# Fourteen instead of eight early units of row block 0, and later places for the steps of sweep 2, in a two-sweep graph kernel

## The chip, the cores and the metric
The kernel runs on one core of a Trainium2 chip. The metric is the device time of one execution in microseconds; before the change it is 603.83 us (median of 3 runs, 603.67 to 604.01).

## What is computed
`adj` is 4096 x 4096, `x` and `x2` are 4096 x 128, all float32. With `ax = adj @ x` and `h = 2 ax + eps ax`, two branches (`x` and `x2`, the same `adj`) each run three layers; their outputs are merged and a layer norm gives the new `x`. Then a graph convolution with the same `adj` and a second layer norm follow:

```python
for i in range(3): h = relu(h @ W[i].T + b[i])          # per branch, W1 and W2
x = layernorm(x + concat(out1, out2) @ Wm.T + bm)
d = sum(adj, axis=1) ** -0.5
x = layernorm(x + relu((d[:, None] * adj * d[None, :]) @ x @ W))
```

## The kernel before, in words
**Tiling.** Rows and columns of `adj` are cut into 8 blocks of 512. A unit is two 128-column strips of one row block, transposed, 128 x 1024 numbers or 512 KB; a pair (row block, column block) has two units. Each number is split into a high part, which TensorE multiplies at full speed, and the rest, the low part: ScalarE writes the high part (`high1`, `high2`), VectorE the low part (`low1`, `low2`), and a product is three matmuls, high x high, low x high, high x low (`product`). `x`, `x2` and the scaled result `hs` are split in the same way. A matmul of a unit has 512 columns; a unit has two halves, so 6 matmuls for one output.

**Sweep 1** has a turn g for each row block, of 16 units. A unit of a turn is multiplied with both `x` and `x2` (12 matmuls), and, where the `hs` of its column block is known already (b < g), also with `hs` (6 more, into bank `ah`). VectorE also adds each unit into `rowacc` for the row sums (`accumulate`); `ROWACC_LAG` says how many units behind the low part this stands. In turn 0 there are also the parts of the x blocks, whose loads lie between the units in SP's queue (`load_x`, `x_high`, `x_low`); unit k of turn 0 uses x block k/2, and the parts of block k/2+1 stand at units k and k+1. In turn g the row block g-1 is finished: scaled sums, three layers per branch, degree root, merge, layer norm, and the split `hs` (`h_normalise`, `h_high`, `h_low`), at the places of `TURN_PE`, `TURN_ACT`, `TURN_DVE`. Inverse square roots are a ScalarE square root, a VectorE reciprocal and one Newton step (`square`, `times_value`, `correct`).

**Sweep 2** multiplies `hs` with the units (i, b) with b >= i, which sweep 1 could not; what sweep 1 did for row i is saved in `part`. `UNITS2` is the order, written out by row in `VISITS2`; `EXTRA` puts some units of row 0 into turn 7, behind its own. Each row has its PSUM bank (`AH2`). While sweep 2 begins, row 7 is finished at the places of `LAST_PE`, `LAST_ACT`, `LAST_DVE`. Each row i of sweep 2 then goes through the steps of `STEP_NAMES`: aggregate (bank plus `part` into `hid`, VectorE), out (product with W, TensorE), relu (ScalarE), add, stats, moments, value (plus epsilon), sqrt (ScalarE), recip, square, fix, rstd, shift, norm (ScalarE), store (GpSimd's queue).

**What sets the order.** All queues are in order and every step is written at a place. On ScalarE and VectorE the place is a step m: step m of sweep 2 first makes the high or low part of unit m, then whatever has m as its place. `LAGS` gives each place of a row's steps as a distance from the row's last unit, `LAST_*` gives those of row 7. TensorE's places count its own units. So a step that stands at ScalarE's step 28 and is used behind TensorE's unit 20 asks that ScalarE be 8 units ahead. The split parts have 12 slots in sweep 2 (4 of `a_hi`/`a_lo` and the x parts that are no longer needed, `SPLIT2`), 4 in sweep 1; raw units have 7, and SP loads into one when the low part and the accumulation of its last unit are done. Six units of sweep 2 (`PRE`) are split during turn 7.

**The tail.** The last row in the order, row 4, is computed in two halves of 256 columns, the right one last (`last_unit`, `half_product`); its steps are those of `TAIL_NAMES`, at the places of `TAIL_LAGS`, counted from the end of the units, where a step is no longer a unit but only an order. Within a step VectorE does aggregate, add, stats, root, norm of the left half, then of the right half, then the steps of the other rows. SP stores each half.

## Time and profile before

| | |
|---|---|
| median of 3 runs | 603.83 us |
| the profiled execution's own time | 603.75 us |
| its span, first to last instruction | 602.0 us |
| TensorE (matmuls) busy | 589.5 us, 98%, 2710 matmuls |
| VectorE busy | 507.5 us, 84% |
| ScalarE busy | 297.4 us, 49% |
| granted TensorE clock, mean | 0.994 |
| read from memory | 109.71 MB |

A busy TensorE is not TensorE at its peak: matmuls are pipelined, and each row's duration runs past the start of the next. The distance between starts is what a matmul costs. PE in the rows is TensorE, DVE VectorE, ACT ScalarE, SPq the DMA queue of SyncE; L551 is line 551 of the kernel before.

### The profile page before, as it was taken

To read this page: it belongs to the slowest core of one execution; us is meant where nothing else is said; L and a number is where in the kernel's file an instruction comes from. 1 tells how busy PE (TensorE), PEld (TensorE's weight loads), DVE (VectorE), ACT (ScalarE), POOL (GpSimd) and SP (SyncE) were. 2 spreads that over 40 slices of the span, in tenths; PEclk is the share of its full clock that TensorE was granted. 3 is DMA by queue.
4 is the path that set the end of the run, shared out by engine and by line. 5 is a ranking of instruction groups with operands and counts; after the bars stand their busy time and mean duration, and the time that the engine had idled before them with its cause. 6 is when DMAs were issued, how large, how long until landed. Compare 5 with 4: busy or idle time off the path is not lost.

```text
span 602.0 us, 7453 instructions
## 1 busy us (share of the span) xinstructions
PE 589.5 (98%) x2710; PEld 486.0 (81%) x2710; DVE 507.5 (84%) x825; ACT 297.4 (49%) x402; POOL 10.9 (2%) x21
## 2 busy tenths in 40 slices
PE   8999999999999999999999999999999999999994
PEld 4787788888888888888888888888888877888893
DVE  5999999989898969896968696787587965999997
ACT  6644543643363255324532363225454255778885
POOL 0000040000000000000000000000000000000001
PEclk9999999999999999999999999999999999999997
DMA  8966863544455435532542353334474555899962
GB/s 302 342 237 220 268 213 105 193 157 141 140 175 172 134 106 182 160 120 88 192 141 87 124 175 114 129 109 136 142 244 163 188 183 201 287 398 348 331 227 88
DMA packets 32996, 112.29 MB, mean 187 GB/s; under 512 B 3968, under 2 KB 4864, under 8 KB 32960
## 3 DMA queue, kind: packets, MB, share of 16 engines
q1 hardware_dynamic: 32112, 109.73, 53.7%
q0 software_dynamic: 560, 1.84, 0.8%
q8 instruction: 21, 0.34, 0.2%
q10 hardware_dynamic: 288, 0.26, 0.2%
q14 instruction: 15, 0.12, 0.1%
HBM read 109.71 MB, written 2.10 MB: 186 GB/s over the span
## 4 chain that ended last, share of the span: by engine, by line
PE 81%; DVE 11%; issue 3%; DMA 2%; SPq 1%; ACT 1%; DVEq 0%
PE sum L905 20%; PE sum L906 20%; PE sum L907 20%; PE ah L905 4%; PE ah L907 4%; PE ah L906 4%; DVE x_lo L551 4%; PE mix L945 2%; DVE a_lo L551 2%; PE mlp L936 2%; PE mlp L927 1%; PE mlp L926 1%; PE mlp L929 1%; DMA part<-x 1%; DMA raw<-adj 1%
## 5 line engine op out<-in xcount | busy, mean ns | idle before, releaser
L391 ACT ACTIVATE a_hi<-raw 128x1024 fp32r<-128x1024 f32 x155 | 163.3, 1061 | 204.9 <-PE ah L907 135.1
L551 DVE TENSOR_TENSOR a_lo<-raw,a_hi 128x1024 fp32r<-128x1024 f32 x155 | 188.8, 1222 | 58.8 <-ACT a_hi L391 58.1
L905 PE MATMUL sum<-a_hi,x_hi 128*128 128x512 f32 x512 | 202.1, 395 | 2.1 <-DVE a_lo L551 2.0
L907 PE MATMUL sum<-a_hi,x_lo 128*128 128x512 f32 x512 | 199.3, 389 | 0.0
L906 PE MATMUL sum<-a_lo,x_hi 128*128 128x512 f32 x512 | 199.3, 389 | 0.0
L568 DVE TENSOR_TENSOR rowacc<-rowacc,raw 128x1024 f32<-128x1024 f32 x120 | 146.4, 1220 | 0.1
L905 PEld LDWEIGHTS sum<-a_hi,x_hi 128*128 128x128 f32 x512 | 96.2, 188 | 24.6 <-issue 4.4
L907 PEld LDWEIGHTS sum<-a_hi,x_lo 128*128 128x128 f32 x512 | 96.1, 188 | 20.2
L906 PEld LDWEIGHTS sum<-a_lo,x_hi 128*128 128x128 f32 x512 | 96.2, 188 | 19.9 <-issue 0.7
L551 DVE TENSOR_TENSOR x_lo<-raw,x_hi 128x1024 fp32r<-128x1024 f32 x44 | 52.4, 1216 | 5.2 <-ACT x_hi L391 5.2
L391 ACT ACTIVATE x_hi<-raw 128x1024 fp32r<-128x1024 f32 x44 | 44.8, 1056 | 12.1 <-PE ah L907 6.7
L905 PE MATMUL ah<-a_hi,hs_hi 128*128 128x512 f32 x124 | 48.4, 390 | 0.0
L907 PE MATMUL ah<-a_hi,hs_lo 128*128 128x512 f32 x124 | 48.3, 389 | 0.0
L906 PE MATMUL ah<-a_lo,hs_hi 128*128 128x512 f32 x124 | 48.2, 389 | 0.0
L416 ACT ACTIVATE hid<-mlp,bias 128x512 f32<-128x512 f32 x48 | 32.7, 688 | 18.4 <-PE mlp L929 12.8
L907 PEld LDWEIGHTS ah<-a_hi,hs_lo 128*128 128x128 f32 x124 | 23.3, 188 | 4.9
L906 PEld LDWEIGHTS ah<-a_lo,hs_hi 128*128 128x128 f32 x124 | 23.3, 188 | 4.8
L905 PEld LDWEIGHTS ah<-a_hi,hs_hi 128*128 128x128 f32 x124 | 23.3, 188 | 4.8
L905 PE MATMUL sum<-x_hi,hs_hi 128*128 128x512 f32 x44 | 18.7, 426 | 0.0
L414 ACT ACTIVATE hs_hi<-mlp,bias 128x512 fp32r<-128x512 f32 x24 | 16.4, 684 | 4.6 <-PE mlp L929 4.6
L619 DVE SCALAR_TENSOR_TENSOR hs_lo<-sum,gain,hs_hi 128x512 fp32r<-128x512 f32 x12 | 8.5, 747 | 12.1 <-ACT hs_hi L406 12.1
L907 PE MATMUL sum<-x_hi,hs_lo 128*128 128x512 f32 x44 | 17.2, 390 | 0.0
(121 smaller groups left out, 562.5 us busy)
## 6 DMA issues: line engine op xcount, KB each, us to landing
raw<-adj SPq DMA_DIRECT2D x199, 512.0 KB, 3.4
res<-x SPq DMA_DIRECT2D x7, 256.0 KB, 5.6
part<-x SPq DMA_DIRECT2D x7, 256.0 KB, 7.3
out<-res POOLq DMA_DIRECT2D x7, 256.0 KB, 2.3
...
```

The source lines that it names most:

```text
L391: nc.scalar.activation(hi[:, c], slot(n), ACT.Copy).then_inc(s_hi, 1)
L414: nc.scalar.activation(hid_hi[br], mlp_bank[br][:, :], ACT.Relu, bias=bias[:, c:c + 1]).then_inc(s_hid, 1)
L416: nc.scalar.activation(hid[br][:, :], mlp_bank[br][:, :], ACT.Relu, bias=bias[:, c:c + 1]).then_inc(s_hid, 1)
L551: nc.vector.tensor_tensor(lo[:, c], slot(n), hi[:, c].bitcast(F32), ALU.subtract).then_inc(s_lo, 1)
L568: nc.vector.tensor_tensor(rowacc[:, :], rowacc[:, :], slot(AT[k]), ALU.add).then_inc(s_acc, 1)
L619: nc.vector.scalar_tensor_tensor(out=hid_lo[br], in0=sum_bank[m % 2][br][:, :], scalar=gain[:, br:br + 1], in1=hid_hi[br].bitcast(F32), op ...
L905: nc.tensor.matmul(acc[:, :], w_hi[:, wc], hi[:, ac], start=first, stop=False)
L906: nc.tensor.matmul(acc[:, :], w_hi[:, wc], lo[:, ac], start=False, stop=False)
L907: return nc.tensor.matmul(acc[:, :], w_lo[:, wc], hi[:, ac], start=False, stop=last)
L926: nc.tensor.matmul(mlp_bank[br][:, :], w_hi[:, c], hid_hi[br], start=True, stop=False)
L936: nc.tensor.matmul(mlp_bank[br][:, :], wts[:, c:c + D], hid[br][:, :], start=True, stop=True).then_inc(s_mlp, 1)
L945: mm = nc.tensor.matmul(mix_bank[:, t * D:(t + 1) * D], hid[br][:, t * P:(t + 1) * P], wts[:, W_MERGE[br]:W_MERGE[br] + D], start=(br == 0 ...
```

## The change
- `EXTRA` holds 14 units of row 0 (column blocks 0 to 6) at steps 2 to 15 of turn 7 instead of 8 at steps 4 to 11. Sweep 2 has 58 units instead of 64 and begins with row 1. The banks of the rows and of the output products change (`AH2`, `z_bank`).
- All places of sweep 2 are new (`LAGS`, `TAIL_LAGS`, `LAST_ACT`, `LAST_DVE`), most of them later relative to the unit.
- The step `value` is gone: the square root takes the variance itself with epsilon as its bias (a tile `eps_all`, set once by GpSimd), and the Newton step adds epsilon in an operation that it has anyway. `degree` writes its result straight to `dinv`, without the copy.
- Rows 0 and 7 have nothing in `part` in sweep 2 (row 7 goes on in the bank of sweep 1, `save_part` of row 7 is gone); their aggregate is a copy and is done by ScalarE (`copy_aggregate`). The bias add of row 7 is done in turn 7.
- In turn 0 the row accumulation of units 1 and 2 comes one unit later (`TURN0_LAG`; from unit 3 on the lags are the old ones). Unit 1 is loaded and split in halves like unit 0, ahead of x block 1; x block 0 is loaded whole from ScalarE's queue instead of in halves from both.

```diff
@@ -32,8 +32,8 @@
-EXTRA = {v: [(0, (v - 4) // UPC, v % UPC)] for v in range(4, 4 + 4 * UPC)}
-VISITS2 = [(0, range(4, 7)), (1, range(1, 7)), (2, range(2, 4)), (0, range(7, 8)), (2, range(4, 7)), (1, range(7, 8)), (3, range(3, 5)),
+EXTRA = {v: [(0, (v - 2) // UPC, v % UPC)] for v in range(2, UPB)}
+VISITS2 = [(1, range(1, 7)), (2, range(2, 4)), (0, range(7, 8)), (2, range(4, 7)), (1, range(7, 8)), (3, range(3, 5)),
            (7, range(7, 8)), (3, range(5, 6)), (2, range(7, 8)), (3, range(6, 8)), (5, range(5, 8)), (6, range(6, 8)),
...
@@ -43,9 +43,10 @@
 ROWS2 = sorted(range(NB), key=lambda i: LAST_OF[i])
 LAST = [LAST_OF[i] for i in ROWS2]
-AH2 = {0: 0, 1: 1, 2: 2, 3: 0, 7: 1, 5: 1, 6: 0, 4: 2}
+AH2 = {0: 0, 1: 1, 2: 2, 3: 0, 7: 3, 5: 1, 6: 0, 4: 2}
...
@@ -53,17 +54,17 @@
-STEP_NAMES = ("aggregate", "out", "relu", "add", "stats", "moments", "value", "sqrt", "recip", "square", "fix", "rstd",
-              "shift", "norm")
+STEP_NAMES = ("aggregate", "out", "relu", "add", "stats", "moments", "sqrt", "recip", "square", "fix", "rstd", "shift",
+              "norm")
 LAGS = [
-    (3, 2, 8, 9, 10, 11, 12, 14, 15, 15, 16, 18, 19, 21),
-    (4, 3, 9, 10, 11, 12, 13, 15, 15, 16, 18, 18, 19, 21),
-    (4, 3, 8, 8, 9, 10, 11, 13, 14, 15, 18, 19, 19, 23),
-    (4, 4, 8, 9, 10, 11, 14, 16, 17, 18, 19, 22, 22, 24),
-    (4, 4, 9, 11, 12, 13, 14, 15, 15, 16, 17, 18, 19, 21),
-    (4, 4, 8, 12, 13, 13, 16, 18, 19, 21, 21, 21, 22, 24),
-    (4, 4, 9, 11, 13, 15, 15, 16, 17, 17, 20, 20, 23, 23),
-    (1, 1, 6, 8, 12, 13, 11, 12, 13, 16, 18, 18, 21, 22),
+    (11, 3, 14, 14, 16, 16, 18, 18, 19, 20, 21, 22, 24),
+    (11, 3, 14, 15, 16, 17, 19, 18, 19, 20, 21, 22, 24),
+    (11, 3, 14, 15, 16, 17, 18, 18, 18, 20, 21, 22, 24),
+    (11, 4, 14, 16, 16, 17, 18, 18, 18, 19, 20, 21, 23),
+    (10, 3, 13, 14, 15, 16, 17, 17, 18, 19, 20, 21, 22),
+    (8, 3, 11, 12, 13, 14, 15, 15, 16, 17, 18, 19, 20),
+    (7, 2, 10, 11, 12, 13, 14, 14, 15, 16, 17, 18, 19),
+    (2, 2, 7, 9, 13, 14, 13, 14, 17, 19, 19, 22, 23),
 ]
...
@@ -71,14 +72,19 @@
 TAIL_LAGS = [
-    (6, 9, 13, 14, 13, 15, 16),
-    (13, 13, 15, 20, 21, 22, 22),
+    (8, 10, 16, 20, 23, 22, 23),
+    (11, 11, 21, 22, 25, 24, 26),
 ]
...
 assert all(STEP_AT[p]["norm"] <= STEP_AT[p + 1]["norm"] for p in range(NB - 2))
+assert all(STEP_AT[p]["recip"] <= STEP_AT[p + 2]["moments"] for p in range(NB - 3))
...
+WHOLE = (0, NB - 1)
+ADDED = [i for i in ROWS2 if i not in WHOLE]
+COPIED = [i for i in ROWS2 if i in WHOLE]
...
@@ -109,7 +115,8 @@
-ROWACC_LAG = {k: min(4, 1 + k // 4) if k < UPB else max(0, 4 - (k - UPB) // 2) for k in range(N1)}
+TURN0_LAG = (1, 1, 2, 2, 2, 2, 2, 2, 3, 3, 3, 3, 4, 4, 4, 4)
+ROWACC_LAG = {k: TURN0_LAG[k] if k < UPB else max(0, 4 - (k - UPB) // 2) for k in range(N1)}
 ROWACC_AFTER = {}
...
@@ -125,9 +132,9 @@
 LAST_PE = {"degree": 0, "layer0": 4, "layer1": 7, "layer2": 10, "merge": 13}
-LAST_ACT = {"sums": 5, "relu0": 9, "degree_sqrt": 9, "relu1": 10, "relu2": 10, "sqrt": 14}
-LAST_DVE = {"bm": 8, "degree_value": 9, "degree": 10, "add": 11, "stats": 12, "moments": 13, "invert": 14, "newton": 15,
-            "norm": 16, "high": 17, "low": 18}
+LAST_ACT = {"sums": 8, "relu0": 11, "degree_sqrt": 12, "relu1": 13, "relu2": 15, "sqrt": 20}
+LAST_DVE = {"degree_value": 10, "degree": 13, "add": 17, "stats": 17, "moments": 18, "invert": 20, "newton": 20,
+            "norm": 21, "high": 21, "low": 22}
...
@@ -313,14 +333,7 @@
-            for h in range(2):
-                sp.dma_start(raw[:, h * BLOCK:(h + 1) * BLOCK], adj[0][:, h * BLOCK:(h + 1) * BLOCK])\
-                  .then_inc(s_a0[h], 16)
-            sp.dma_start(piece(res, 0, 1), x1[0][:, HALF:]).then_inc(s_x0[0][1], 16)
-            sp.dma_start(piece(part, 0, 1), x2[0][:, HALF:]).then_inc(s_x0[1][1], 16)
             for n, (kind, k) in enumerate(STREAM):
-                if n == 0:
-                    continue
                 if kind == "turn":
...
@@ -331,7 +344,12 @@
                         sp.wait_ge(s_acc, acc_count(STREAM[n - RAW_SLOTS][1]))
-                sp.dma_start(slot(n), adj[source]).then_inc(s_raw[n % RAW_SLOTS], 16)
+                if n < FIRST:
+                    for h in range(2):
+                        c = slice(h * BLOCK, (h + 1) * BLOCK)
+                        sp.dma_start(slot(n)[:, c], adj[source][:, c]).then_inc(s_a0[n][h], 16)
+                else:
+                    sp.dma_start(slot(n), adj[source]).then_inc(s_raw[n % RAW_SLOTS], 16)
                 if n < UPB and n % UPC == 1 and n // UPC + 1 < NB:
...
@@ -365,18 +384,18 @@
         def _(act):
-            act.dma_start(piece(res, 0, 0), x1[0][:, :HALF]).then_inc(s_x0[0][0], 16)
-            act.dma_start(piece(part, 0, 0), x2[0][:, :HALF]).then_inc(s_x0[1][0], 16)
+            act.dma_start(cols(res, 0), x1[0]).then_inc(s_x0[0], 16)
+            act.dma_start(cols(part, 0), x2[0]).then_inc(s_x0[1], 16)
             def x_high_first(br, h):
-                act.wait_ge(s_x0[br][h], 16)
+                act.wait_ge(s_x0[br], 16)
                 nc.scalar.activation(piece(x_hi[br], 0, h), piece((res, part)[br], 0, h), ACT.Copy)\
...
-            def high_first(h):
-                act.wait_ge(s_a0[h], 16)
-                nc.scalar.activation(a_hi[:, h * BLOCK:(h + 1) * BLOCK], raw[:, h * BLOCK:(h + 1) * BLOCK],
-                                     ACT.Copy).then_inc(s_hi, 1)
+            def high_first(n, h):
+                c = slice(n * UNIT + h * BLOCK, n * UNIT + (h + 1) * BLOCK)
+                act.wait_ge(s_a0[n][h], 16)
+                nc.scalar.activation(a_hi[:, c], raw[:, c], ACT.Copy).then_inc(s_hi, 1)
...
@@ -421,9 +440,20 @@
-            def square_root(call, q=0):
-                act.wait_ge(s_root[q], call * ROOT_STEPS + 1)
-                nc.scalar.activation(root[q][:, JT:2 * JT], root[q][:, 0:JT], ACT.Sqrt).then_inc(s_sqrt[q], 1)
+            def degree_root(m):
+                act.wait_ge(s_root[0], root_count(2 * m) + 1)
+                nc.scalar.activation(root[0][:, JT:2 * JT], root[0][:, 0:JT], ACT.Sqrt).then_inc(s_sqrt[0], 1)
...
+            def deviation(q, moments, count):
+                act.wait_ge(moments, count)
+                nc.scalar.activation(root[q][:, JT:2 * JT], meanvar[q][:, 1:2 * JT:2], ACT.Sqrt,
+                                     bias=eps_all[:, :]).then_inc(s_sqrt[q], 1)
...
+            def copy_aggregate(p, i):
+                act.wait_ge(s_used, NA + LAST[p] + 1)
+                if p >= 2:
+                    act.wait_ge(s_z, p - 1)
+                nc.scalar.activation(hid[p % 2][:, :], ah2_bank[AH2[i]][:, :], ACT.Copy).then_inc(s_copied, 1)
...
@@ -586,27 +620,20 @@
-            def square(r, call, q=0):
-                dve.wait_ge(s_root[q], call * ROOT_STEPS + 2)
-                nc.vector.tensor_tensor(fix[q], r, r, ALU.mult).then_inc(s_root[q], 1)
...
-            def times_value(call, q=0):
-                dve.wait_ge(s_root[q], call * ROOT_STEPS + 3)
-                nc.vector.scalar_tensor_tensor(out=fix[q], in0=fix[q], scalar=-0.5, in1=value[q],
+            def square(r, call, q=0, first=0):
+                dve.wait_ge(s_root[q], root_count(call, q) + first + 1)
+                nc.vector.scalar_tensor_tensor(out=fix[q], in0=r, scalar=-0.5, in1=r,
                                                op0=ALU.mult, op1=ALU.mult).then_inc(s_root[q], 1)
-            def correct(r, done, call, q=0):
-                dve.wait_ge(s_root[q], call * ROOT_STEPS + 4)
+            def times_variance(call, q=0):
+                dve.wait_ge(s_root[q], root_count(call, q) + 2)
+                nc.vector.scalar_tensor_tensor(out=fix[q], in0=meanvar[q][:, 1:2 * JT:2], scalar=LN_EPS, in1=fix[q],
+                                               op0=ALU.add, op1=ALU.mult).then_inc(s_root[q], 1)
...
+            def correct(r, done, call, q=0, first=0):
+                dve.wait_ge(s_root[q], root_count(call, q) + first + 3)
                 nc.vector.scalar_tensor_tensor(out=r, in0=fix[q], scalar=1.5, in1=r,
                                                op0=ALU.add, op1=ALU.mult).then_inc(done, 1)
...
-            def invert(r, call):
-                reciprocal(r, call)
-                square(r, call)
...
-            def newton(r, done, call):
-                times_value(call)
-                correct(r, done, call)
...
@@ -637,10 +664,12 @@
             def degree(m):
-                invert(dcur[:, :], m * 2)
-                newton(dcur[:, :], s_dinv, m * 2)
-                dve.wait_ge(s_dinv, 2 * m + 1)
-                nc.vector.tensor_copy(dinv[:, m * JT:(m + 1) * JT], dcur[:, :]).then_inc(s_dinv, 1)
+                r = dinv[:, m * JT:(m + 1) * JT]
+                reciprocal(r, m * 2)
+                square(r, m * 2, 0, 1)
+                dve.wait_ge(s_root[0], root_count(m * 2) + 3)
+                nc.vector.tensor_tensor(fix[0], fix[0], value[0], ALU.mult).then_inc(s_root[0], 1)
+                correct(r, s_dinv, m * 2, 0, 1)
...
@@ -764,12 +793,9 @@
                     dve.wait_ge(s_z, p - 1)
-                if i == 0:
-                    nc.vector.tensor_copy(hid[p % 2][:, :], ah2_bank[AH2[i]][:, :]).then_inc(s_agg, 1)
-                else:
-                    dve.wait_ge(s_part, i)
-                    nc.vector.tensor_tensor(hid[p % 2][:, :], ah2_bank[AH2[i]][:, :], cols(part, i),
-                                            ALU.add).then_inc(s_agg, 1)
+                dve.wait_ge(s_part, i)
+                nc.vector.tensor_tensor(hid[p % 2][:, :], ah2_bank[AH2[i]][:, :], cols(part, i), ALU.add)\
+                  .then_inc(s_agg, 1)
...
@@ -1040,20 +1065,21 @@
                 j0 = b * JT + u * UT
-                if m == FIRST_OF[i] and i > 0:
...
-                    if i == 1:
-                        pe.wait_ge(s_part, NB - 1)
-                    elif i == 2:
-                        pe.wait_ge(s_hid, hid_count(NB - 1) + 2)
+                if m == FIRST_OF[i] and i not in WHOLE:
...
+                    if BEFORE2[i] is not None:
+                        pe.wait_ge(*aggregated(BEFORE2[i]))
+                    elif AH2[i] == 1:
+                        pe.wait_ge(s_hid, hid_count(NB - 2) + 2)
+                        pe.wait_ge(s_hid_lo, hid_lo_count(NB - 2) + 2)
                     else:
-                        pe.wait_ge(s_agg, ROWS2.index(BEFORE2[i]) + 1)
+                        pe.wait_ge(s_hid, hid_count(NB - 1) + HID_STEPS[NB - 1])
                 pe.wait_ge(s_h, b + 1)
...
                     mm = product(ah2_bank[AH2[i]], hs_hi, hs_lo, j0 + half, split2(m), half,
-                                 i > 0 and m == FIRST_OF[i] and half == 0, m == LAST_OF[i] and half == UT - 1)
+                                 i not in WHOLE and m == FIRST_OF[i] and half == 0, m == LAST_OF[i] and half == UT - 1)
                     if half == UT - 1:
```

## Rows read from the trace of the kernel before

**Rows 1.** Page, part 1: busy us, share of the span, instructions of each engine.
```profile
PE 589.5 (98%) x2710; PEld 486.0 (81%) x2710; DVE 507.5 (84%) x825; ACT 297.4 (49%) x402; POOL 10.9 (2%) x21
```

**Rows 2.** Order of time, TensorE: start us, us, engine, line, operation, output and inputs.
```profile
506.58 0.47 PE L905 MATMUL ah<-a_hi,hs_hi 128*128 128x512 f32 x1
...
521.66 0.39 PE L905 MATMUL sum<-a_hi,hs_hi 128*128 128x512 f32 x1
```

**Rows 3.** Waits of TensorE: who waited for whom: us, times, longest.
```profile
PE sum L1037 <- DVE hid L783: 2.4, 2, 1.7
PE sum L905 <- DVE a_lo L551: 2.0, 2, 1.5
```

**Rows 4.** Order of time, 587.3 to 602: the tail.
```profile
587.45 0.28 PE L1031 MATMUL mlp<-x_hi,hs_lo 128*128 128x256 f32 x1
...
587.71 0.36 PE L1029 MATMUL mlp<-x_hi,hs_hi 128*128 128x256 f32 x1
...
591.24 0.28 PE L1031 MATMUL mlp<-x_hi,hs_lo 128*128 128x256 f32 x1
...
592.22 0.71 PE L1037 MATMUL sum<-wts,hid 128*128 128x128 f32 x4 [0.70 <-DVE hid L783]
...
592.97 0.63 ACT L433 ACTIVATE rowacc<-sum,dinv 128x128 f32<-128x128 f32 x2
...
593.78 0.42 DVE L790 TENSOR_TENSOR res<-rowacc,res 128x256 f32<-128x256 f32 x1
594.12 0.42 DVE L783 TENSOR_TENSOR hid<-mlp,part 128x256 f32<-128x256 f32 x1
594.45 0.48 DVE L797 BATCH_NORM_STATS2 wts<-res 128x6 f32<-128x128 f32 x2
...
594.96 0.25 DVE L801 BATCH_NORM_AGGREGATE wts<-wts 128x2 f32<-128x6 f32 x2
...
595.45 0.20 ACT L439 ACTIVATE wts<-wts 128x2 f32<-128x2 f32 x1 [0.22 <-DVE wts L805]
...
595.69 0.17 DVE L810 RECIPROCAL wts<-wts 128x2 f32<-128x2 f32 x1 [0.21 <-ACT wts L439]
...
596.69 0.60 DVE L822 TENSOR_SCALAR res<-res,wts 128x128 f32<-128x128 f32 x2
597.20 0.48 DVE L797 BATCH_NORM_STATS2 wts<-res 128x6 f32<-128x128 f32 x2
...
599.23 0.60 DVE L822 TENSOR_SCALAR res<-res,wts 128x128 f32<-128x128 f32 x2
```

**Rows 5.** Groups by form: line engine op, shapes, count, busy us, mean ns, idle.
```profile
L661 DVE TENSOR_SCALAR root<-meanvar 128x4 f32<-128x4 f32 x15 | 2.5, 169 | 0.3
```

**Rows 6.** Order of time, 8 to 31.5: units 2 to 8 of turn 0.
```profile
17.29 1.22 DVE L568 TENSOR_TENSOR rowacc<-rowacc,raw 128x1024 f32<-128x1024 f32 x1
...
19.16 0.63 ACT L384 ACTIVATE x_hi<-res 128x512 fp32r<-128x512 f32 x1 [1.57 <-DMA part<-x]
...
19.82 0.69 DVE L544 TENSOR_TENSOR x_lo<-res,x_hi 128x512 fp32r<-128x512 f32 x1 [0.17 <-ACT x_hi L384]
20.77 1.23 DVE L551 TENSOR_TENSOR a_lo<-raw,a_hi 128x1024 fp32r<-128x1024 f32 x1 [0.26 <-ACT a_hi L391]
...
29.40 1.22 DVE L551 TENSOR_TENSOR a_lo<-raw,a_hi 128x1024 fp32r<-128x1024 f32 x1
...
30.82 0.41 PE L905 MATMUL sum<-a_hi,x_hi 128*128 128x512 f32 x1
```

**Rows 7.** Order of time, VectorE: row 7's add, low part of unit 18, `h_low`.
```profile
506.86 0.69 DVE L676 TENSOR_TENSOR res<-mix,res 128x512 f32<-128x512 f32 x1 [0.98 <-PE mix L945]
...
517.90 1.22 DVE L551 TENSOR_TENSOR a_lo<-raw,a_hi 128x1024 fp32r<-128x1024 f32 x1
519.03 1.13 DVE L699 SCALAR_TENSOR_TENSOR hs_lo<-res,dcur,hs_hi 128x128 fp32r<-128x128 f32 x4
```

**Rows 8.** Busy time by stretch: window, each engine, TensorE clock, DMA share, GB/s.
```profile
532.00:544.00 12.00, 12.00 (x59) 10.08 (x58) 11.33 (x20) 9.41 (x14) 0.00 (x0) 1.00 1.02 408
```

144 lines of the change are left out of this document (79 added, 65 removed).

## The prediction
> **What bounds the kernel now.** I read the page's busy times first, then the waits of TensorE, then the order of time at the two ends of the span, and then the stretch between. TensorE is busy 98% of the span [rows 1], and its matmuls start one behind the other: the first matmuls of units 7 and 18 of sweep 2 are 15.08 us apart, 1.37 us for a unit of 6 matmuls of 512 columns [rows 2]. The change adds and removes no matmul (14 + 58 units instead of 8 + 64), so a gain can only come out of time in which TensorE does not start matmuls. Its waits name two such places [rows 3], beside the start of the warm-up: 2.0 us for `a_lo` in the first 20 us, and 2.4 us for `hid` in the tail. From the last product of sweep 2 to the end the span is set by a chain through VectorE, ScalarE and TensorE. I looked at the starts of the matmuls from 20 to 587 us and found no gap that a later step could give back. So the sum has three terms: tail, start, and whatever new stall sweep 2 gets.
>
> **Tail.** Count from the start of the last matmul, E = 591.24 [rows 4]. Before, the chain is late because VectorE is in order: the left half was summed long before E, but its aggregate comes behind row 6's add, statistics and moments, so the left output product starts at 592.22 = E+0.98, and the right aggregate, placed behind the left add, waits until 594.12 although its bank was ready at 591.52. The last normalise starts at 599.23 = E+7.99. In the changed kernel nothing of rows 5 and 6 but two small steps is left on VectorE at that point, the left aggregate is placed eight empty steps after the last low part and is done before E, and the right aggregate is ahead of the left add. The chain with the durations of [rows 4]:
> left product E+0.24 (one matmul spacing and its load); its relu 0.75 later (592.22 to 592.97), E+0.99; left add 0.81 later (592.97 to 593.78), E+1.80; statistics 0.42 and 0.15 of dependence, E+2.37; aggregation 0.51 later (594.45 to 594.96), E+2.88; root 0.29 later, without the add of epsilon (0.17, [rows 5]) that stood between, E+3.17; reciprocal 0.24 later (595.45 to 595.69), E+3.41, pushed to E+3.47 by the right add. From here VectorE never rests: three small steps at 0.2, right statistics E+4.16, their aggregation 0.51, the left normalise 0.51 (596.69 to 597.20), the right reciprocal E+5.44 (its root is ready at E+5.2), four steps of 0.2, last normalise E+6.24. What follows it (0.60, the store of 128 KB, the end) stays. Gain 7.99 - 6.24 = 1.75 us. The right product, relu and add lie beside the left chain. Before, TensorE also lost 0.14 us at 587.45 to 587.71, where the last low part was late [rows 4]; with the row steps earlier that goes. Tail: -1.9 us. Bounds: -1.0, if row 6's two last steps and its normalise still push into the chain, and -2.3, if the dependences shrink.
>
> **Start.** The gaps there look like a gain: unit 1 now comes in halves, one load earlier in SP's queue, and the second accumulation of row sums is put off, so unit 3 no longer waits behind it. But the row that decides is unit 8. From 19.82 us VectorE is busy without rest, at 2.875 us per unit against TensorE's 2.74 for 12 matmuls (low part, x low part, accumulation: 20.77 to 29.40 are three units), and unit 8 starts at 30.82, 0.2 us after its low part [rows 6]. Whatever TensorE wins before unit 8 it gives back there; only VectorE's own work ahead of unit 8 counts. That work is the same six accumulations. What moves is one of them: before, the accumulation at 17.29 fills the time in which x block 3 is awaited (ScalarE idles 1.57 us for it and starts at 19.16); in the changed kernel accumulation 1 has that place, and accumulation 2 comes behind the x low part that waits. So after 19.82: x low part 0.60, accumulation 1.14, low part of unit 5 at 21.56 instead of 20.77, and the same sequence behind it: unit 8 starts 0.79 us later. It is a loss unless x block 3 lands earlier. Its bytes stand at the same place in the queue. The first loads are cut otherwise (x block 0 in whole rows of 2 KB, both from ScalarE's queue; unit 1 in two pieces), for which I take 0.15 us. Start: +0.64 us. Bounds: -0.25 (x block 3 a full 1 us earlier; then VectorE is bound by the chain before it) and +1.1 (it lands 0.3 us later, since SP's loads of unit 1 no longer have the queue to themselves). The later accumulations also free raw slots later, so loads 8 and 9 go out 2 and 3 us later; the first of them is wanted by the low part of unit 8 at 29.40, far behind.
>
> **Turn 7.** Six more extra units of 1.37 us for TensorE, each with a high part on ScalarE and a low part of 1.13 us on VectorE (517.90 to 519.03, [rows 7]). The densest place is step 13, where VectorE does root, normalise, high and low of row 6 (3.6 us) beside two low parts and an accumulation, 7 us against 5.4 of TensorE; with four split slots the low part of the next unit is still some 2 us early. Cost 0. If that cover were gone it would cost up to 1.6 us, the difference, once. The bias add of row 7 (0.60) moves here from sweep 2 and is covered likewise. In every turn VectorE loses the add of epsilon and the copy of the degree's root (0.17 each), beside TensorE: 0. The square root with epsilon as its bias reads another tile of 4 columns and costs what it did.
>
> **Sweep 2.** Removed from VectorE there: 6 low parts, 7 adds of epsilon (of 15 in all, 0.17 each, [rows 5]), two aggregates (0.6 each, now copies on ScalarE), the bias add. All of it lies beside TensorE, so it is worth nothing by itself. What can cost are the later places, which lean on a lead of ScalarE and VectorE over TensorE. Taken with lag between place and use: row 0's copy stands at ScalarE step 28 and its product behind TensorE's unit 20, a lead of 8 units; row 7's copy 8; row 1's aggregate 8; rows 2 and 3 7; rows 5 and 6 5. The slots allow 12. Is the lead there? Before, ScalarE was blocked at step 10 by the second relu of row 7 and VectorE idled with it; now those relus stand at 11 to 15, so four to five high and low parts more are done before the merge. The tightest use is unit (0,7,0), unit 16: it needs row 7's `hs`. Before, the add starts at 506.86, the end of the merge, and `hs_lo` runs from 519.03 for 1.13, 13.3 us in all with the low parts of units 12 to 18 between [rows 7]. Now there are five low parts between instead of seven, 2.3 us less, no add of epsilon, 0.2 less, and four dependences of 0.2 that no low part fills, 0.8 more: 11.7 us, plus 0.1 for a late low part ahead of the add. TensorE reaches unit 16 nine units after the merge, 9 x 1.37 = 12.3. Slack 0.5 us. Row 1's aggregate: 14 low parts (15.8) and some 2.7 us of row steps later, 30.3; TensorE asks for it after 22 units and one output product (0.9), 31.0: slack 0.7. The others have 2 us and more. Cost 0, up to 1.5 if both slip.
> The loads must keep pace: a unit of 512 KB in 1.37 us. With the queue full they ran at 408 GB/s [rows 8], 1.29 us a unit. The Trainium skill (DMA: Bandwidth & Descriptors, Where 436 GB/s comes from) has transfers from HBM bound at about 358 GB/s per core, an estimated 1.46 us a unit, slower than TensorE. By it those 14 units would take 20.4 us instead of 18.5 and row 1's product would stand 1.2 us, 603.7 in the sum. The trace disagrees, with 408 over 12 us.
>
> **Sum.** -1.9 + 0.64 + 0 = -1.26 us. On the profiled execution (603.75; span 602.0, 1.75 around it) that is 602.5; it stands 0.08 under the median 603.83, so the median would be 602.6 at most. I say 602.5. The 0.2% that a measurement of this kernel can tell is 1.2 us, so the forecast sits on that line.
>
> **Rivals.**
> Start free (0.15): x block 3 lands 0.8 us or more earlier, since 1 KB rows are gone from the queue; the start costs nothing and the time is 603.75 - 1.9 = 601.8. Against it: the same bytes are ahead of it.
> Small stalls (0.26): the start costs its full 0.8 and unit 16 or row 1's product waits 0.3 to 1.5 us (loads that run below the rate of TensorE are one way to it, with 0.03 of this), or the tail gives 1.0 only: 602.9 to 604.6.
> The lead is missing (0.10): before, the low part of unit 18 ends at 519.1 and TensorE starts that unit at 521.66 [rows 2, 7], a lead of two units. If the lead stays near 3 units where 8 are asked, TensorE stands behind unit 20 for 5 more units of load and split, 5 x 1.3 = 6.5 us, once (afterwards the lead is there): 602.5 + 6.5 = 609. It decides for slower from a missing lead of two units (2.6 us), 605.1.
> The forecast itself has 0.49, 601.9 to 602.9; three quarters of it is more than 0.2% faster.
>
> **Chances and range.** Faster: 0.15 + 0.37 = 0.52. Within 0.2%: 0.12 + 0.26 = 0.38. Slower: 0.10. Range 601.3 to 604.5: the free start and the small stalls are in, the missing lead and the ends of the others are out.
>
> **What would show it.** Tail: left output product 0.2 to 0.3 us behind the last matmul, last normalise 6.2 us behind it (7.99 before). Start: unit 8 starts at 31.4 (30.82 before), low part of unit 5 near 21.4, and from unit 9 on the whole trace 0.6 us later. Sweep: no wait of TensorE for `hs_lo`, for the copies or for an aggregate; `hs_lo` of row 7 done 11.8 us after the merge. A wait of TensorE over 1 us between 500 and 580 would make the prediction wrong, and so would unit 8 before 30.8.

## The result: 0.4% faster, twice what was forecast

601.32 us (601.06 to 602.25, 6 runs) against 603.79 us before (603.67 to 604.35, 6 runs): ratio 0.9957, 95% interval 0.9947 to 0.9968. The forecast was 602.5. The profiled execution took 601.55 us, its span 599.6 instead of 602.0.

The page's busy times of the changed kernel, and the waits of TensorE (who waited for whom: us, times, longest):

```profile
PE 590.4 (98%) x2710; PEld 486.1 (81%) x2710; DVE 503.5 (84%) x799; ACT 300.9 (50%) x404; POOL 11.0 (2%) x22
PE mix L988 <- POOL eps_all L371: 1.3, 1, 1.3
PE sum L928 <- DVE a_lo L585: 0.8, 1, 0.8
```

The wait for `hid` in the tail is gone [rows 3], and of the 2.0 us for `a_lo` 0.8 are left, one wait ahead of unit 5. Between unit 8 and the last matmul there is no wait; the stall of 0.14 us at 587.45 [rows 4] is gone, and the stretch takes 560.33 us instead of 560.42. The tail in order of time, from the last matmul (E = 591.20) on, without TensorE's weight loads:

```profile
591.20 0.28 PE L1056 MATMUL mlp<-a_hi,hs_lo 128*128 128x256 f32 x1
...
591.32 1.39 PE L1062 MATMUL sum<-wts,hid 128*128 128x128 f32 x8
591.52 0.42 DVE L809 TENSOR_TENSOR hid<-mlp,part 128x256 f32<-128x256 f32 x1 [2.19 <-PE mlp L1056]
591.97 0.62 ACT L463 ACTIVATE rowacc<-sum,dinv 128x128 f32<-128x128 f32 x2 [0.95 <-PE sum L1062]
...
592.62 0.42 DVE L816 TENSOR_TENSOR res<-rowacc,res 128x256 f32<-128x256 f32 x1 [0.68 <-ACT rowacc L463]
592.75 0.63 ACT L463 ACTIVATE rowacc<-sum,dinv 128x128 f32<-128x128 f32 x2 [0.16 <-PE sum L1062]
593.08 0.49 DVE L823 BATCH_NORM_STATS2 wts<-res 128x6 f32<-128x128 f32 x2
593.60 0.25 DVE L827 BATCH_NORM_AGGREGATE wts<-wts 128x2 f32<-128x6 f32 x2
593.77 0.39 DVE L816 TENSOR_TENSOR res<-rowacc,res 128x256 f32<-128x256 f32 x1
593.89 0.30 ACT L469 ACTIVATE wts<-wts,eps_all 128x2 f32<-128x2 f32 x1 [0.51 <-DVE wts L827]
594.21 0.17 DVE L833 RECIPROCAL wts<-wts 128x2 f32<-128x2 f32 x1
...
594.88 0.48 DVE L823 BATCH_NORM_STATS2 wts<-res 128x6 f32<-128x128 f32 x2
...
596.05 0.16 DVE L833 RECIPROCAL wts<-wts 128x2 f32<-128x2 f32 x1
...
596.83 0.60 DVE L848 TENSOR_SCALAR res<-res,wts 128x128 f32<-128x128 f32 x2
```

These answer [rows 4]. The output product follows the last matmul by 0.12 us, VectorE has idled 2.19 us before the right aggregate, so nothing of rows 5 and 6 is ahead of it, and the last normalise starts at E+5.63 (E+7.99 before): 2.36 us gained. E itself moved from 591.24 to 591.20. So the two profiled spans differ by the tail alone, and the start, which was to lose 0.64, lost 0.05: unit 8 starts at 30.87 (30.82 before). ScalarE and VectorE at that start, the wait for x block 3:

```profile
18.48 0.63 ACT L403 ACTIVATE x_hi<-res 128x512 fp32r<-128x512 f32 x1 [1.57 <-DMA part<-x]
...
17.08 1.22 DVE L585 TENSOR_TENSOR a_lo<-raw,a_hi 128x1024 fp32r<-128x1024 f32 x1
19.14 0.69 DVE L578 TENSOR_TENSOR x_lo<-res,x_hi 128x512 fp32r<-128x512 f32 x1 [0.84 <-ACT x_hi L403]
19.75 1.22 DVE L602 TENSOR_TENSOR rowacc<-rowacc,raw 128x1024 f32<-128x1024 f32 x1
20.89 1.22 DVE L585 TENSOR_TENSOR a_lo<-raw,a_hi 128x1024 fp32r<-128x1024 f32 x1
...
29.50 1.22 DVE L585 TENSOR_TENSOR a_lo<-raw,a_hi 128x1024 fp32r<-128x1024 f32 x1
```

The order is the forecast one, with accumulation 2 (19.75) behind the x low part that waits. But the high part of x block 3 starts at 18.48 and not at 19.16 [rows 6]. Whether that is the new first loads, and whether it is worth its 0.68 us, is what the experiments had to tell.

### The profile page after: what moved, and what is told of

Same layout as the page of the kernel before. It is cut to its first block, busy times and chain, and to the rows that moved or that the text cites. A ratio compares the mean times of both kernels' runs of the same rounds, so it can differ in the third digit from the quotient of the medians.

```text
span 599.6 us, 7434 instructions
## 1 busy us (share of the span) xinstructions
PE 590.4 (98%) x2710; PEld 486.1 (81%) x2710; DVE 503.5 (84%) x799; ACT 300.9 (50%) x404; POOL 11.0 (2%) x22
## 4 chain that ended last, share of the span: by engine, by line
PE 95%; DMA 2%; DVE 1%; SPq 1%; issue 0%; ACT 0%; DVEq 0%
PE sum L928 23%; PE sum L930 22%; PE sum L929 22%; PE ah L928 4%; PE ah L930 4%; PE ah L929 4%; PE mix L968 2%; DMA part<-x 2%; PE mlp L959 2%; PE mlp L949 1%; PE mlp L952 1%; PE mlp L950 1%; PE sum L1045 1%; PE mlp L929 1%; PE mlp L930 1%; PE mlp L928 1%
## 5 line engine op out<-in xcount | busy, mean ns | idle before, releaser
L410 ACT ACTIVATE a_hi<-raw 128x1024 fp32r<-128x1024 f32 x160 | 169.3, 1061 | 219.4 <-PE ah L930 146.9
L585 DVE TENSOR_TENSOR a_lo<-raw,a_hi 128x1024 fp32r<-128x1024 f32 x160 | 194.2, 1219 | 55.8 <-ACT a_hi L410 55.4
L585 DVE TENSOR_TENSOR x_lo<-raw,x_hi 128x1024 fp32r<-128x1024 f32 x38 | 45.0, 1215 | 5.5 <-ACT x_hi L410 5.5
L930 PE MATMUL ah<-a_hi,hs_lo 128*128 128x512 f32 x116 | 45.1, 389 | 0.0
L929 PE MATMUL ah<-a_lo,hs_hi 128*128 128x512 f32 x116 | 45.1, 389 | 0.0
L928 PE MATMUL ah<-a_hi,hs_hi 128*128 128x512 f32 x116 | 45.1, 389 | 0.0
L410 ACT ACTIVATE x_hi<-raw 128x1024 fp32r<-128x1024 f32 x38 | 39.0, 1059 | 3.7 <-DMA raw<-adj 1.4
L928 PE MATMUL sum<-x_hi,hs_hi 128*128 128x512 f32 x52 | 21.9, 420 | 0.0
L929 PE MATMUL sum<-x_lo,hs_hi 128*128 128x512 f32 x52 | 20.3, 390 | 0.0
L928 PE MATMUL sum<-a_hi,hs_hi 128*128 128x512 f32 x48 | 19.0, 395 | 0.0
```

What stands on the lines that cost most here:

```text
L410: nc.scalar.activation(hi[:, c], slot(n), ACT.Copy).then_inc(s_hi, 1)
L585: nc.vector.tensor_tensor(lo[:, c], slot(n), hi[:, c].bitcast(F32), ALU.subtract).then_inc(s_lo, 1)
L928: nc.tensor.matmul(acc[:, :], w_hi[:, wc], hi[:, ac], start=first, stop=False)
L929: nc.tensor.matmul(acc[:, :], w_hi[:, wc], lo[:, ac], start=False, stop=False)
L930: return nc.tensor.matmul(acc[:, :], w_lo[:, wc], hi[:, ac], start=False, stop=last)
```

## The experiments

All are read beside the kernel before on the same chip. "Span" is the median over all timed executions of a kernel; single executions of one kernel differ by up to 2.5 us, those of the kernel before by up to 3.4, and in the profiles most of the difference lies in the first 31 us, so medians and the order of time are both given. The changed kernel ran 17 times in three groups: median span 599.4. That of the kernel before was 602.35 to 602.8 from group to group, and a difference taken across groups is uncertain by as much: e1, e2, e3 and e5 ran beside a kernel before of 602.8, the others beside 602.35 to 602.6. In after_third and e7_value_back TensorE loses 0.95 and 1.37 us more between 47 and 58 us, which their last matmul holds.

| run | ratio to before, 95% interval | span, median (runs) | x block 3 | unit 8 | last matmul |
|---|---|---|---|---|---|
| before, first profile | | | 19.16 | 30.82 | 591.24 |
| before_again | 0.9997 (0.9988 to 1.0005) | 602.4 (11) | 18.89 | | 592.26 |
| changed | 0.9957 (0.9947 to 0.9968) | 599.4 (6) | 18.48 | 30.87 | 591.20 |
| after_again | 0.9954 (0.9934 to 0.9974) | 599.5 (6) | 17.89 | 30.28 | 590.87 |
| after_third | 0.9954 (0.9942 to 0.9967) | 599.4 (5) | 18.59 | 30.99 | 592.27 |
| e1_lag_old | 0.9937 (0.9922 to 0.9952) | 598.95 (4) | 18.37 | | 590.67 |
| e2_start_old | 0.9966 (0.9955 to 0.9977) | 600.5 (10) | 18.93 | 31.32 | 591.68 |
| e10_start_undone | 0.9955 (0.9942 to 0.9968) | 600.0 (8) | 19.07 | | 591.53 |
| e3, e3b | 0.9958, 0.9966 | 600.3 (9) | 18.48, 19.02 | 30.88, 31.41 | 591.29, 591.74 |
| e4, e4b | one run, 0.9947 | 599.1 (6) | 17.68, 18.01 | 30.07, 30.40 | 590.40, 591.00 |
| e12_before_x0_whole | 0.9978 (0.9968 to 0.9987) | 601.1 (12) | 17.91 | | 590.17 |
| e5_pairs | 0.9936 (0.9916 to 0.9956) | 598.95 (4) | 17.67 | 28.98 | 589.32 |
| e6_tail_order | 0.9975 (0.9964 to 0.9985) | 600.4 (7) | 18.12 | 30.51 | 590.83 |
| e7_value_back | 0.9959 (0.9944 to 0.9974) | 600.15 (10) | 18.81 | 31.20 | 592.90 |
| e8_extra8 | 0.9950 (0.9935 to 0.9965) | 599.25 (4) | 18.09 | 30.48 | 590.79 |
| e9_relu_early | 1.0089 (1.0073 to 1.0106) | 607.5 (4) | 17.68 | 30.08 | 597.75 |
| e11_pairs_tail | 0.9922 (0.9899 to 0.9946) | 598.05 (4) | 17.89 | 29.20 | 589.52 |

Column "x block 3" is the start of its high part on ScalarE, "unit 8" the start of its first matmul; below the first row it is left empty where TensorE comes to unit 8 without a gap.

**The start: lags.** e1:

```diff
-TURN0_LAG = (1, 1, 2, 2, 2, 2, 2, 2, 3, 3, 3, 3, 4, 4, 4, 4)
+TURN0_LAG = (1, 1, 1, 1, 2, 2, 2, 2, 3, 3, 3, 3, 4, 4, 4, 4)
```

> The changed kernel with the old row-sum lags of turn 0 (1, 1, 1, 1 instead of 1, 1, 2, 2 for the first four units), all else as changed. Theory (VectorE's own work ahead of unit 8 sets the start): accumulation 2 again fills the wait for x block 3, so the low part of unit 5 starts at 20.1 instead of 20.89 and unit 8 at about 30.1 instead of 30.87; every later matmul and the end are 0.7 to 0.8 us earlier than in the changed kernel, 600.6 us. Rival (the later places are what made the start no slower; TensorE's early gaps count): unit 3 starts later and unit 8 at 31 or later, time 601.3 or more.

The low part of unit 8 starts at 28.61, 0.89 earlier, but the last matmul only 0.53 earlier (590.67). TensorE now stops ahead of unit 3:

```profile
15.22 0.39 PE L930 MATMUL sum<-a_hi,x_lo 128*128 128x512 f32 x1
16.55 0.47 PE L928 MATMUL sum<-a_hi,x_hi 128*128 128x512 f32 x1 [0.94 <-DVE a_lo L585]
```

From 16.55 on it runs without a stop. The theory's sign holds, its size does not (0.7 to 0.8 forecast): with the old lags TensorE's stop ahead of unit 3 sets the end, and not VectorE's low part of unit 8.

**The start: first loads.** e2 puts back all first loads, e10 the loads and the lags, e3 and e3b the halves of x block 0, e4 and e4b the whole load of unit 1.

```diff
-            act.dma_start(cols(res, 0), x1[0]).then_inc(s_x0[0], 16)
-            act.dma_start(cols(part, 0), x2[0]).then_inc(s_x0[1], 16)
+            act.dma_start(piece(res, 0, 0), x1[0][:, :HALF]).then_inc(s_x0[0][0], 16)
+            act.dma_start(piece(part, 0, 0), x2[0][:, :HALF]).then_inc(s_x0[1][0], 16)
...
+                        sp.dma_start(piece(res, 0, 1), x1[0][:, HALF:]).then_inc(s_x0[0][1], 16)
+                        sp.dma_start(piece(part, 0, 1), x2[0][:, HALF:]).then_inc(s_x0[1][1], 16)
```
```diff
-FIRST = 2
+FIRST = 1
```

> The changed kernel with the first loads of the kernel before (x block 0 in halves of 1 KB rows on both queues, unit 1 as one load, split and multiplied whole); the new lags stay. Theory (the first loads brought x block 3 0.68 us earlier, and that paid for the later accumulation): x block 3's high part starts at 19.1 to 19.2 on ScalarE instead of 18.48, unit 8 at 31.4 to 31.6 instead of 30.87, time 0.6 us above the changed kernel, 601.9 us. Rival (x block 3 came earlier for another reason, such as the scatter of one execution): high part of x block 3 at 18.5 again, unit 8 at 30.9, 601.3 us.

> The changed kernel with x block 0 alone loaded as before (in halves of 1 KB rows, the left ones from ScalarE's queue, the right ones from SP's between units 0 and 1); unit 1 stays in two pieces. Theory (the 1 KB rows cost the queues their rate at 5 to 6 us): x block 3's high part starts at 19.1 or later and unit 8 at 31.4 or later, as with both loads undone. Rival (the number of SP's issues ahead of x block 3 sets when it lands; the two pieces of unit 1 add one, the right halves of x block 0 two): each issue costs about 0.06 us or more, so x block 3 lands later still than with both undone, at 19.3 or later. Second rival (neither): 18.5 and 30.9, 601.3 us.

> The changed kernel with unit 1 loaded, split and multiplied whole, as before; x block 0 stays in whole 2 KB rows from ScalarE's queue. With both loads undone x block 3's high part stood at 18.93 and all matmuls from unit 8 on 0.48 us later; with x block 0's halves alone 18.48 and 0.03 later. Theory (the cut of unit 1 is what brings x block 3 forward): x block 3 at 18.9, unit 8 at 31.3, span 600.1. Rival (only the two together do it, as a sum of queue entries of small rows): 18.5 and 30.9, span 599.6 to 599.7.

> The changed kernel with the whole start of the kernel before: its first loads and its lags of the row sums. Theory (earlier loads and later accumulation cancel): x block 3 at 18.8 to 19.2, unit 8 at 30.6 to 30.9 as in the kernel before (11.66 behind x block 3, or bound by the stall ahead of unit 3), span 599.3 to 599.7, within 0.3 us of the changed kernel. Rival (the start edits gain by themselves, by the earlier unit 1): span 600.2 or more. Second rival (they cost the forecast 0.64): span 598.9 to 599.1.

e2: near the theory, 18.93 (19.1 to 19.2 forecast) and 31.32 (31.4 to 31.6), last matmul 0.48 later. e3's profile has 18.48 with the halves where its theory wanted 19.1, e4's 17.68 with unit 1 whole where its theory wanted 18.9, while the four executions of e3 have a median span of 600.25, 0.85 above the changed kernel: one profile is not enough where executions differ by 0.8 us. With the changed kernel measured again beside the parts:

> The changed kernel itself, beside which the next three are read. Theory (its start is set by the landing of x block 3, which scatters): unit 8 starts 12.39 us behind the high part of x block 3 (in seven profiles with the new lags so far 30.07 to 31.32 for 17.68 to 18.93), wherever that lies; from there to the last matmul 560.3 us; the last normalise at E+5.6. Rival: unit 8 does not follow x block 3, off that line by more than 0.1.

> Again the changed kernel with x block 0 alone loaded in halves of 1 KB rows, with more rounds beside the changed kernel on the same chip. Theory (the 1 KB rows, four transfers instead of two on two queues, cost the loads behind them their time): median span 0.7 to 1.0 us above the changed kernel's. Rival (unit 1 in two pieces is what brings the gain): within 0.3.

> Again the changed kernel with unit 1 loaded, split and multiplied whole. Theory (the rows of x block 0 are what matters): median span within 0.3 us of the changed kernel's, or under it, since one transfer less stands ahead of x block 3. Rival (the pieces of unit 1 bring the gain): 0.7 to 1.0 above.

> The changed kernel itself, as the measure of the other two on this chip. Theory: unit 8 starts 12.39 us behind x block 3's high part, median span 599.3 to 599.6. Rival: another chip's loads land otherwise, and span and x block 3 go together all the same.

> The kernel before itself, profiled a second time. Theory (its first loads make x block 3 land late by rule): x block 3's high part at 18.9 or later (19.16 in the first profile; 18.93 and 19.07 with the old first loads in the changed kernel), against 17.68 to 18.81 with the new ones. Rival (chance): 18.5 or earlier. Unit 8 starts 11.66 behind x block 3, or as TensorE comes from unit 3 without a gap, 13.8 to 13.9 behind its start, whichever is later.

Both forecasts for the parts hold: halves of x block 0 cost 0.9 us (600.3 in 9 executions against 599.4 in 17), unit 1 in pieces brings nothing (599.1 without it). after_again misses one of its own: from unit 8 to the last matmul it has 560.6 us, not 560.3. Over all profiles x block 3 starts at 18.48 to 19.16 with the halves (six, median 18.98) and at 17.68 to 18.81 without them (eleven with the same order of steps, median 18.09). All twelve profiles with the new lags and that order have unit 8 12.39 to 12.40 us behind x block 3. Two of them:

```profile
18.48 0.63 ACT L403 ACTIVATE x_hi<-res 128x512 fp32r<-128x512 f32 x1 [1.57 <-DMA part<-x]
30.87 0.47 PE L928 MATMUL sum<-a_hi,x_hi 128*128 128x512 f32 x1
```
(changed) and e3b:
```profile
19.02 0.63 ACT L406 ACTIVATE x_hi<-res 128x512 fp32r<-128x512 f32 x1 [1.57 <-DMA part<-x]
31.41 0.47 PE L931 MATMUL sum<-a_hi,x_hi 128*128 128x512 f32 x1
```

In e10 the old lags bound the start ahead of unit 3 again (17.44), and its last matmul is 0.33 and 0.66 us later than those of the changed kernel and after_again. Its median span is 0.5 above that of after_again, between the theory and its first rival, but the executions overlap (599.4 to 601.0 against 599.3 to 600.7) and the two ratios are nearly equal (0.9955 and 0.9954): that the start edits together gain is not shown. What is ruled out is the second rival, the forecast's loss of 0.64: it wanted e10 at 598.9 to 599.1, under all eight executions. Last, the one edit alone in the kernel before:

```diff
 # in the kernel before
-            sp.dma_start(piece(res, 0, 1), x1[0][:, HALF:]).then_inc(s_x0[0][1], 16)
-            sp.dma_start(piece(part, 0, 1), x2[0][:, HALF:]).then_inc(s_x0[1][1], 16)
...
+            act.dma_start(cols(res, 0), x1[0]).then_inc(s_x0[0], 16)
+            act.dma_start(cols(part, 0), x2[0]).then_inc(s_x0[1], 16)
```

> The kernel before with one edit of the change: x block 0 in whole 2 KB rows, both transfers from ScalarE's queue; unit 1 stays one load, the lags and the tail are the old ones. Theory (the 1 KB rows hold back every later load): x block 3's high part at 17.7 to 18.5 instead of 18.9 to 19.2, unit 1's low part earlier, TensorE's gap ahead of unit 1 0.5 us instead of 1.6 to 2.1, no lower clock behind it, unit 8 at 30.0 to 30.4 (bound by the stall ahead of unit 3), median span 1.0 us under the kernel before, 601.4 instead of 602.4. Rival (the gain needs the other start edits): span 602.1 or more.

1.3 us less (601.1 against 602.4 in the same group, ratio clear of 1), x block 3 at 17.91, TensorE's gap ahead of unit 1 0.7 (0.5 forecast). Alone in the kernel before, this one edit brings 1.3 of the 3.0 us between the median spans of the two kernels; in the changed kernel the later accumulation takes part of it back.

**The tail.** e6 lets the right aggregate stand behind the left add; e7 has the add of epsilon back:

```diff
-    (11, 11, 21, 22, 25, 24, 26),
+    (16, 16, 21, 22, 25, 24, 26),
```
```diff
+                dve.wait_ge(s_tail[half], 3)
+                nc.vector.tensor_scalar(tail_value[half], tail_var[half], LN_EPS, None, ALU.add).then_inc(s_tail[half], 1)
...
-                nc.scalar.activation(tail_sroot[half], tail_var[half], ACT.Sqrt, bias=eps_all[:, :]).then_inc(s_tail_sqrt[half], 1)
+                nc.scalar.activation(tail_sroot[half], tail_value[half], ACT.Sqrt).then_inc(s_tail_sqrt[half], 1)
```

> The changed kernel with one step of the tail put back: the aggregate of the right half stands behind the left half's add on VectorE instead of ahead of it. The last matmul stays at 591.2. Theory (VectorE's order sets the tail's chain): the aggregate takes 0.33 between left add and left statistics, the right product, relu and add come 0.8 us later, the left reciprocal waits behind the right add, the last normalise starts at E+6.35 instead of E+5.63; 0.7 us longer, span 600.3. So of the 2.36 us gained in the tail this order would be 0.7 and the rest that rows 5 and 6 are out of the way. Rival (the dependences between engines set it and VectorE has room beside them): 0.1 us or less.

> The changed kernel with the add of epsilon back in the tail as a VectorE step of its own in each half, ahead of a square root without bias. Theory (each step on the chain counts with its dependence): 0.13 us for the left half and as much for the right one, the step's 0.2 less the 0.09 by which the root with a bias tile is longer; last normalise at E+5.9 instead of E+5.63, 0.3 us longer. Rival (the root with the bias tile, 0.29 instead of 0.20 us, eats the gain): within 0.1 us of E+5.63.

e6 in order of time (E = 590.83):

```profile
592.26 0.43 DVE L816 TENSOR_TENSOR res<-rowacc,res 128x256 f32<-128x256 f32 x1 [3.29 <-ACT rowacc L463]
592.60 0.42 DVE L809 TENSOR_TENSOR hid<-mlp,part 128x256 f32<-128x256 f32 x1
...
593.82 0.63 ACT L463 ACTIVATE rowacc<-sum,dinv 128x128 f32<-128x128 f32 x2 [1.59 <-PE sum L1062]
594.34 0.29 ACT L469 ACTIVATE wts<-wts,eps_all 128x2 f32<-128x2 f32 x1
594.48 0.42 DVE L816 TENSOR_TENSOR res<-rowacc,res 128x256 f32<-128x256 f32 x1 [0.79 <-ACT rowacc L463]
...
597.43 0.60 DVE L848 TENSOR_SCALAR res<-res,wts 128x128 f32<-128x128 f32 x2
```

E+6.60, 0.97 behind the changed kernel (0.7 forecast). What I had not seen is that ScalarE is in order too: the left root (594.34) stands behind the right relu, which is late with its aggregate. e7: E+5.97, 0.34 more, as the theory had it (0.3). Added up, these two steps are 1.3 of the 2.36 us. That the rest comes from rows 5 and 6 being out of VectorE's way is read from the traces; no run puts their old places back.

**Sweep 2.** e8 has 8 units in turn 7 and 64 in sweep 2; e9 the relus at their old steps:

```diff
-EXTRA = {v: [(0, (v - 2) // UPC, v % UPC)] for v in range(2, UPB)}
-VISITS2 = [(1, range(1, 7)), ...
+EXTRA = {v: [(0, (v - 4) // UPC, v % UPC)] for v in range(4, 4 + 4 * UPC)}
+VISITS2 = [(0, range(4, 7)), (1, range(1, 7)), ...
```
```diff
-LAST_ACT = {"sums": 8, "relu0": 11, "degree_sqrt": 12, "relu1": 13, "relu2": 15, "sqrt": 20}
+LAST_ACT = {"sums": 5, "relu0": 9, "degree_sqrt": 12, "relu1": 10, "relu2": 10, "sqrt": 20}
```

> The changed kernel with 8 units of row block 0 in turn 7 and 64 in sweep 2, as before; the steps' places counted from a row's last unit stay, and so do all other edits. Theory (six units more or fewer in turn 7 are the same matmuls without a gap and bring nothing by themselves): last matmul at 591.2 within 0.1, no wait of TensorE in sweep 2, span 599.6 within 0.15. Rival (they took VectorE's load out of sweep 2 and thereby freed the tail): VectorE's last low part is later than 581.6, row 6's steps push into the tail, the last normalise starts at E+6 or later, up to E+8: 0.4 to 2.4 us longer.

> The changed kernel with row 7's sums and relus at ScalarE's old steps in sweep 2 (5, 9, 10, 10 instead of 8, 11, 13, 15). Theory (the later places pay for the lead of ScalarE and VectorE): ScalarE stands at step 10 until TensorE's unit 5 is done, near 509.5; at the merge's end, 515.2, VectorE has three or four low parts fewer behind it, so row 7's hs_lo is done about 3.4 to 4.5 us later than 526.5 and TensorE's unit 16 waits for it 1.5 to 3 us; the time is 602.8 to 604.3. Rival (ScalarE catches up at 1.05 us a unit against TensorE's 1.37 and the slots are full again in time): no wait of TensorE, span 599.6 within 0.1.

e8: 560.31 us from unit 8 to the last matmul, 560.33 in the changed kernel, and the same tail. So between these two profiles the 14 units instead of 8 are worth 0.02 us. e9: the sign right, the size far off. Its wait, the merge, VectorE at row 7's add, and the stretches of TensorE (busy us, matmuls, granted clock, DMA share, GB/s):

```profile
PE sum L928 <- DVE hs_lo L723: 5.5, 1, 5.5
...
512.36 1.95 PE L968 MATMUL mix<-wts,hid 128*128 128x128 f32 x16
...
512.14 3.50 DVE L585 TENSOR_TENSOR x_lo<-raw,x_hi 128x1024 fp32r<-128x1024 f32 x3 [6.30 <-ACT x_hi L410]
...
520.78 0.69 DVE L700 TENSOR_TENSOR res<-mix,res 128x512 f32<-128x512 f32 x1
...
526.00:532.00 6.00, 0.59 (x3) 0.71 0.93 315
532.00:535.00 3.00, 2.87 (x7) 0.50 0.89 224
535.00:538.00 3.00, 3.00 (x14) 0.94 0.86 262
```
and the same place in the changed kernel:
```profile
513.17 1.95 PE L968 MATMUL mix<-wts,hid 128*128 128x128 f32 x16
515.23 0.69 DVE L700 TENSOR_TENSOR res<-mix,res 128x512 f32<-128x512 f32 x1
```

VectorE idles 6.30 us because ScalarE stands in the relus. In the changed kernel the add starts 2.06 us behind the merge's first matmul, here 8.42 us, behind work that had not been done by then: 6.4 us later, where I had counted three or four low parts, 3.4 to 4.5. It was five of them (5.7) and the four small steps of the degree's root (0.7), which the changed kernel has done by 508.4. On top of the wait TensorE's clock falls to 1.2 GHz (0.50) and its next matmuls start 0.42 apart instead of 0.23. Counted from unit 8, the last matmul is 7.3 us late. So the lead that the later relus buy is needed: without it TensorE waits.

**A version below both.** e5 splits both halves of an x block behind the odd unit, so that unit 5 no longer waits, by mere order, for x block 3, which it does not read. e11 adds an interleaved tail.

```diff
-                    if g == 0 and v == 1:
-                        x_low(2)
-                    if g == 0 and 0 < v < 2 * NB - 2:
-                        x_low(v + 2)
+                    if g == 0 and v % 2 == 1 and v < 2 * NB - 2:
+                        x_low(v + 1)
+                        x_low(v + 2)
```
(the same for `x_high`), and in the tail:
```diff
-                    if TAIL_AT["root"][half] == m:
-                        tail_invert(half)
+                    if TAIL_AT["root"][half] == m and half == 0:
+                        for h2, step in ((0, 0), (0, 1), (1, 0), (0, 2), (1, 1), (0, 3), (1, 2), (1, 3)):
+                            tail_invert(h2, step)
```

> The changed kernel, but in turn 0 both halves of an x block are split behind the odd unit (x block 3 behind the high and low part of unit 5, whose matmuls do not read it) instead of one behind each unit. Nothing is added or removed. Theory (unit 5 waits for x block 3 only by the order of the steps; nothing else bounds TensorE ahead of unit 8): the low part of unit 5 follows that of unit 4, at about 18.3 instead of 20.89, TensorE runs without a gap from unit 4 at 18.45 on, at 2.72 us a unit, and unit 8 starts at 29.3 to 29.5 instead of 30.87: 1.4 us less, 599.9 us. Rival (the raw units or x blocks themselves land too late): a gap stays ahead of unit 6, unit 8 at 30.2 or later, gain under 0.7 us. Second rival: the sweep gives it back, the same start but 601.3 us.

> The version with both halves of an x block split behind the odd unit, and beside it the tail's order changed once more: the right half's statistics stand ahead of the left half's reciprocal, and the four small steps of both halves are interleaved, so that each fills the other's dependence. Theory (the chain on VectorE has idle dependences to fill, some 0.6 us): last normalise at E+5.3 instead of E+5.63; with the start's 1.9 us the span is 597.4 and the time 599.1 to 599.5, under both kernels. Rival (VectorE's order in the tail is not what limits, or the left half's later normalise makes the last store later): E+5.6 or more, span 597.7 or more.

e5: TensorE runs from unit 2 (12.55) on, unit 8 starts at 28.98, the last matmul at 589.32, 1.9 us earlier than in the changed kernel's profile. Not all of that is the edit: x block 3 came 0.81 us earlier by scatter (17.67). In e5 and in e11 unit 8 is 11.31 us behind x block 3 instead of 12.39, so the edit is worth 1.1 us (1.4 forecast). It was the fastest of its four executions (597.7 to 599.9), and the median is only 0.45 below the changed kernel's. Its VectorE rows, beside those of the changed kernel above:

```profile
17.26 1.22 DVE L601 TENSOR_TENSOR rowacc<-rowacc,raw 128x1024 f32<-128x1024 f32 x1
18.40 1.22 DVE L584 TENSOR_TENSOR a_lo<-raw,a_hi 128x1024 fp32r<-128x1024 f32 x1
19.54 0.68 DVE L577 TENSOR_TENSOR x_lo<-res,x_hi 128x512 fp32r<-128x512 f32 x1
```

e11: last normalise at E+5.3, span 8.08 behind the last matmul instead of 8.40. Median 600.08 us (span 598.05) against 601.44 (599.5) for the changed kernel on the same chip. The intervals of their ratios overlap, with 4 and 6 runs, but the spans do not: all four (597.6 to 598.9) are under all six (599.3 to 600.7).

## Why the prediction was wrong in size

- **What bounds the kernel: held.** No matmul added or removed, and every gain came out of the two ends.
- **Tail, -1.9 forecast, -2.36 and the stall of 0.14 measured.** The mechanism held: the right aggregate's place (e6) and the add of epsilon (e7) are on the chain. The term was 0.6 too small, and the measured one is past its bound of -2.3. I had chained distances between starts from [rows 4], and these held other work. Product to relu 0.75: now 0.65, since ScalarE no longer takes a root of row 6 first (0.21, from 592.76 to the relu at 592.97). Relu to left add 0.81: now 0.65. Add to statistics 0.57: now 0.46. Right statistics to right reciprocal 1.28: now 1.17. And the product at E+0.12, not E+0.24.
- **Epsilon as bias "costs what it did": missed, small.** 292 ns for the root with the bias tile (15 of them) against 201 ns without. ScalarE: Activation LUTs of the Trainium skill (What ACT_TABLE_LOAD costs) has 93 ns for each operand that is a pointer; the trace agrees, with 91. The step is worth 0.17 a half (e7: 0.34 for both) all the same.
- **Start, +0.64 forecast, -0.5 in the medians (after_again against e10), a gain not clear of the scatter, but not the loss: the step that failed.** The sign that was to speak against the prediction, unit 8 before 30.8, is there in after_again (30.28), and not in the first profile (30.87). Three of its parts:
  - "Its bytes stand at the same place in the queue": for all that the first loads could change I took 0.15 us. Without the halves of x block 0, which are 1 KB rows, x block 3 starts 0.89 us earlier (medians), which is worth 0.9 us (e3, e3b) to 1.3 us (e12). This was the rival "start free", to which I gave 0.15.
  - The later accumulation costs what it was to cost where VectorE's chain decides: the low part of unit 8 at x block 3 + 11.02 instead of + 10.24 [rows 6], 0.78 for the 0.79 forecast. In the whole kernel the medians have 0.45 to 0.5 (e1 against the changed kernel, e10 against e2; both across groups, so only roughly), because
  - "whatever TensorE wins before unit 8 it gives back there" is true for the new lags only. With the old ones TensorE's stop ahead of unit 3 is as late: in e1, e10 and e12 the last matmul comes 574.0 to 574.1 us behind the start of unit 3 (16.55, 17.44, 16.16). So it was in the kernel before:
```profile
16.92 0.47 PE L905 MATMUL sum<-a_hi,x_hi 128*128 128x512 f32 x1 [0.58 <-DVE a_lo L551]
```
From this start of unit 3 to unit 8 at 30.82 TensorE has no gap. The two bounds stood within 0.1 us of each other, and I read the one that did not hold TensorE up as the only one.
- **Turn 7, 0: held** (e8, 0.02 us), the extras and their low parts lie beside TensorE.
- **Sweep 2, 0: held.** `hs_lo` of row 7 is done at 526.5, 11.3 us behind its add (11.8 forecast), unit 16 starts at 527.24. The slack was 0.7 us (0.5 forecast); e9 shows the price where it is gone. Loads kept pace, 400 GB/s over 532 to 544.
- **Sum.** -2.5 (tail) and -0.5 (start) are -3.0, and 3.0 lie between the median spans of one group (602.4 and 599.4). The times at the top are 2.5 apart, and the spans of the two profiled executions 2.4: in that of the changed kernel x block 3 lay 0.4 above its median, and in that of the kernel before the clock did not fall (last section).
